# The output projection's gate columns on VectorE: 64 multiplies with running sums instead of TensorE's transposes and products

## What was changed

The 512 x 8 gate columns are made on VectorE. The gate weights are copied to all 128 partitions by two broadcast loads of 1 MB each, into the query buffer's first slot and the part of the stage that the query matrix has left. Then 64 multiplies with running sums, each over 256 of the 512 columns of one chunk of the output matrix with one expert's weights, give the two halves of every dot product; one addition joins them. Ten multiplies are done in a step from step 7 on: four after the split of the turned tile (`x_lo`), three after the keys are read out, three after the keys are mapped. The last four come in step 13. Each writes its products into bank 7. TensorE's transposes and products of the gate columns and ScalarE's four copies go; `gate_columns`, now the column sums alone, stays in step 12. ScalarE's high part and VectorE's low part are read from the new buffer in step 13, as before.

```diff
@@ -6,6 +6,7 @@
 
 
 
+import itertools
 from contextlib import ExitStack
 
 import concourse.bass as bass
@@ -147,6 +148,7 @@
         gw = sa("gw", [P, KC, 2 * E])
         bot = sa("bot", [P, KC])
         gate_sums = sa("gate_sums", [P, 2 * E])
+        wog = sa("wog", [P, 3, KC, E])
         lgx = sa("lgx", [P, NTILES, E])
         lgs = sa("lgs", [P, NTILES, E])
         dm = sa("dm", [P, NT])
@@ -223,7 +225,7 @@
         std_done, shift2_done = n_("std_done"), n_("shift2_done")
         gw_landed, gw_hi, gw_lo = n_("gw_landed"), n_("gw_hi"), n_("gw_lo")
         gwb_done = n_("gwb_done")
-        wot_full, wot_read = n_("wot_full"), n_("wot_read")
+        gw_spread, wog_done = n_("gw_spread"), n_("wog_done")
         wog_full, wog_hi, wog_lo, sums_read = n_("wog_full"), n_("wog_hi"), n_("wog_lo"), n_("sums_read")
         lgs_done = n_("lgs_done")
         half_zeroed, o_zeroed = n_("half_zeroed"), n_("o_zeroed")
@@ -266,7 +268,11 @@
         FRESH = TAIL - OUT
         Z_MOVES = NTILES - NT
         GATES = 9
-        GATE_STEPS = (GATES + 2, GATES + 3)
+        GATE_END = GATES + 4
+        GATE_DOTS = [(c, e, half) for c in range(KC) for e in range(E) for half in range(2)]
+        DOT_STEPS = range(7, GATE_END + 1)
+        DOTS = (4, 3, 3)
+        gw_rows = [qp[:, 0].rearrange("p c (d e) -> p (c d) e", e=E), stage[:, 0].rearrange("p (d e) -> p d e", e=E)]
         LOGITS, GATE_VALUES, CHOICES, COUNTS, POSITIONS, RECORDS = ((0, 0, 1), (1, 1, 2), (1, 1, 3), (2, 2, 4), (2, 2, 5),
                                                                      (2, 2, 6))
         SCATTERS = ((3, 4, 5, 6), (2, 3, 4, 5))
@@ -305,12 +311,6 @@
         def z_cols(v):
 
             return bank[5][:, Z0:Z0 + W] if v < Z_MOVES else bank[3][:, 0:W]
-
-        wot = qp[:, 0]
-
-        def turn_bank(c):
-
-            return bank[(5, 6, 7, 5)[c]]
 
         def quad_tokens(row):
 
@@ -524,6 +524,12 @@
             for t in range(1, STEPS):
                 if t - 1 in range(X_QUADS, NTILES):
                     send_x(t - 1)
+                if t == DOT_STEPS[0] - 1:
+                    sp.wait_ge(st_lo, 6)
+                    for half in range(2):
+                        sp.dma_start(gw_rows[half].rearrange("p d e -> p (d e)"),
+                                     gate_w[D // 2 * half:D // 2 * (half + 1), :].rearrange("d e -> (d e)")
+                                     .partition_broadcast(P)).then_inc(gw_spread, 16)
                 if tile_at(t, -3) is not None:
                     load_x(t + 3)
                 if t == 4:
@@ -927,11 +933,6 @@
                     act.wait_ge(o_full, v - 1)
                 split_hi(src, at_hi[:, v % 2], att_hi_done)
 
-            def gate_turned(c):
-
-                act.wait_ge(wot_full, c + 1)
-                nc.scalar.activation(wot[:, c, :], turn_bank(c)[:], ACT.Copy).then_inc(wot_read, 1)
-
             def normalize_x1(v):
 
                 act.wait_ge(shift2_done, v + 1)
@@ -980,15 +981,9 @@
                     if t == MATRIX_STEPS[m_]:
                         matrix_hi(m_, 0)
                         matrix_hi(m_, 1)
-                if t == GATES:
-                    for c in range(KC - 1):
-                        gate_turned(c)
-                if t == GATES + 1:
-                    gate_turned(KC - 1)
-                if t == GATE_STEPS[-1] + 1:
-                    act.wait_ge(wog_full, 1)
-                    nc.scalar.activation(whi["o"][:, :, D:DE],
-                                         bank[6][:, 0:KC * E].rearrange("p (c e) -> p c e", e=E), ACT.Copy).then_inc(wog_hi, 1)
+                if t == GATE_END:
+                    act.wait_ge(wog_done, len(GATE_DOTS) + 1)
+                    nc.scalar.activation(whi["o"][:, :, D:DE], wog[:, 2], ACT.Copy).then_inc(wog_hi, 1)
                 v = tile_at(t, TURN_A)
                 if v is not None and v >= A_QUADS:
                     act.wait_ge(att_full, v - A_QUADS + 1)
@@ -1449,10 +1444,32 @@
                 dve.wait_ge(x_back, 16 * (v - X_QUADS + 1))
                 quads_turned(x32[:], xn[:, v % 2, :]).then_inc(x_turned, 1)
 
+            dots = iter(enumerate(GATE_DOTS))
+
+            def gate_dots(t, count):
+
+                if t not in DOT_STEPS:
+                    return
+                for k, (c, e, half) in itertools.islice(dots, count):
+                    if k == 0:
+                        dve.wait_ge(gw_spread, 32)
+                    if e == 0 and half == 0 and c % 2 == 0:
+                        dve.wait_ge(st_landed[2 + c // 2], 32)
+                    cols = slice(D // 2 * half, D // 2 * (half + 1))
+                    if k >= 2:
+                        dve.wait_ge(wog_done, k - 1)
+                    ve_.scalar_tensor_tensor(out=bank[7][:, D // 2 * (k % 2):D // 2 * (k % 2 + 1)], in0=matrix_half(3, c // 2)[:, c % 2, cols], scalar=1.0,
+                                             in1=gw_rows[half][:, :, e], op0=ALU.mult, op1=ALU.mult,
+                                             accum_out=wog[:, half, c, e:e + 1]).then_inc(wog_done, 1)
+                if t == GATE_END and count == DOTS[0]:
+                    dve.wait_ge(wog_done, len(GATE_DOTS))
+                    ve_.tensor_tensor(wog[:, 2], wog[:, 0], wog[:, 1], ALU.add).then_inc(wog_done, 1)
+
             for t in range(STEPS):
                 v = tile_at(t, TURN_X)
                 if v is not None and v < X_QUADS:
                     x_lo(bank[0], v)
+                gate_dots(t, DOTS[0])
                 v = tile_at(t, TURN_X)
                 if v is not None and v >= X_QUADS:
                     x_rows_turned(v)
@@ -1465,11 +1482,12 @@
                     dve.wait_ge(small_landed, 80)
                     ve_.tensor_tensor(gw[:, :, E:2 * E], gw[:, :, 0:E], bot[:].unsqueeze(2).to_broadcast([P, KC, E]),
                                       ALU.mult).then_inc(gwb_done, 1)
-                if t == GATE_STEPS[-1] + 1:
+                if t == GATE_END:
                     dve.wait_ge(wog_hi, 1)
-                    ve_.tensor_tensor(wlo["o"][:, :, D:DE], bank[6][:, 0:KC * E].rearrange("p (c e) -> p c e", e=E),
-                                      whi["o"][:, :, D:DE].bitcast(F32), ALU.subtract).then_inc(wog_lo, 1)
-                    ve_.tensor_copy(gate_sums[:], bank[6][:, KC * E:KC * E + 2 * E]).then_inc(sums_read, 1)
+                    ve_.tensor_tensor(wlo["o"][:, :, D:DE], wog[:, 2], whi["o"][:, :, D:DE].bitcast(F32),
+                                      ALU.subtract).then_inc(wog_lo, 1)
+                    dve.wait_ge(wog_full, 1)
+                    ve_.tensor_copy(gate_sums[:], bank[6][:, 0:2 * E]).then_inc(sums_read, 1)
                     dve.wait_ge(sums_read, 1)
                 if t == QUERY - 1:
                     dve.wait_ge(small_landed, 80)
@@ -1492,6 +1510,7 @@
                     if v == 0:
                         dve.wait_ge(small_landed, 80)
                     keys(v)
+                gate_dots(t, DOTS[1])
                 v = tile_at(t, TURN_X)
                 if v is not None and v >= X_QUADS:
                     x_lo(x32, v)
@@ -1507,6 +1526,7 @@
                 v = tile_at(t, VK)
                 if v is not None:
                     keys_mapped(v)
+                gate_dots(t, DOTS[2])
                 v = tile_at(t, TURN_A)
                 if v is not None and v < A_QUADS:
                     a_lo(a32, v)
@@ -1797,26 +1817,11 @@
                 mm_(cum_bank(b)[:, 0:R], upper[:], c2, start=True, stop=True)
                 mm_(cum_bank(b)[:, R:2 * R], ones[:], c2, start=True, stop=True).then_inc(cum_full, 1)
 
-            def gate_turn(c):
-
-                if c == 0:
-                    pe.wait_ge(st_lo, 8)
-                if c == KC - 1:
-                    pe.wait_ge(wot_read, 1)
-                turn(turn_bank(c), matrix_half(3, c // 2)[:, c % 2, :], True).then_inc(wot_full, 1)
-
-            def gate_products(c):
-
-                pe.wait_ge(wot_read, KC)
-                for k in range(KC):
-                    mm_(bank[6][:, E * c:E * (c + 1)], wot[:, c, P * k:P * (k + 1)], gw[:, k, 0:E], start=(k == 0),
-                        stop=(k == KC - 1))
-
             def gate_columns():
 
                 pe.wait_ge(gwb_done, 1)
                 for k in range(KC):
-                    ins = mm_(bank[6][:, KC * E:KC * E + 2 * E], ones[:], gw[:, k, :], start=(k == 0), stop=(k == KC - 1))
+                    ins = mm_(bank[6][:, 0:2 * E], ones[:], gw[:, k, :], start=(k == 0), stop=(k == KC - 1))
                 ins.then_inc(wog_full, 1)
 
             def attention_rows(t):
@@ -1873,19 +1878,12 @@
                     product(pair_v[:, 512:V0 + DE], rows_,
                             lambda k: (whi["v"][:, k, 512 - V0:DE], wlo["v"][:, k, 512 - V0:DE]), KC, first=False,
                             shared=True).then_inc(v_full, 1)
-                if t in GATE_STEPS:
-                    gate_products(2 * GATE_STEPS.index(t))
```

(9 more changed lines are left out.)

## The program it belongs to

```python
# x: 4 x 1024 x 512, float32
x = x + attention(layernorm(x), q_w, q_b, k_w, k_b, v_w, v_b, o_w, o_b)   # linear attention: elu(q)+1, elu(k)+1
x = x + moe(layernorm(x), gating_w, w1, b1, w2, b2)

def moe(x, ...):
    gates = softmax(x_flat @ gating_w)          # 512 x 8
    topk_w, topk_idx = top_k(gates, 2)          # two of 8 experts, capacity 1280
    ...                                          # relu(x w1 + b1) w2 + b2 on each expert's tokens, weighted sum
```

## Where the time went without the edit

| what | value |
|---|---|
| median of 3 runs | 1952.11 us (1950.67 to 1956.21) |
| the profiled execution | 1950.27 us, its span 1948.7 us, granted clock 0.998 |
| TensorE busy | 1924.0 us, 99% |
| VectorE busy | 1018.5 us, 52% |
| ScalarE busy | 631.4 us, 32% |
| chain that ended last | TensorE 96%, VectorE 1%, issue 1% |
| VectorE's read of the accumulator after a multiply with running sum (8 in the stretch from 395 to 450 us) | 83 ns each |

### Profiler output for the unedited kernel

One profiled execution on the slowest core, in us unless ns is written; L12 is line 12 of the kernel. 1 busy time (PEld: TensorE's weight loads), 2 busy tenths in 40 slices (PEclk: granted clock), 3 DMA queues, 4 the chain that ended last, 5 costly groups with the idle time before them and its releaser, 6 DMA issues.

```text
span 1948.7 us, 31017 instructions
## 1 busy us (share of the span) xinstructions
PE 1924.0 (99%) x10114; PEld 1696.3 (87%) x10115; DVE 1018.5 (52%) x1857; ACT 631.4 (32%) x977; POOL 811.7 (42%) x972
## 2 busy tenths in 40 slices
PE   8999999999999999999999999999999999999997
PEld 7899999998898899888888888888888888988996
DVE  5467787868534644464443624544436336345442
ACT  4434444445312422243222312332224224223321
POOL 2122236376654453445444233354434343432532
PEclk9999999999999999999999999999999999999999
DMA  7245455458122511242114303321044044133211
GB/s 181 88 125 165 148 170 150 124 147 244 27 40 65 158 35 32 55 143 58 29 35 125 88 16 86 110 63 27 17 129 108 16 110 123 25 92 106 59 30 24
DMA packets 150990, 174.06 MB, mean 89 GB/s; under 512 B 40366, under 2 KB 94766, under 8 KB 150928
## 3 DMA queue, kind: packets, MB, share of 16 engines
q1 hardware_dynamic: 120560, 134.16, 22.8%
q0 software_dynamic: 30368, 39.11, 11.4%
HBM read 124.33 MB, written 53.11 MB: 91 GB/s over the span
## 4 chain that ended last, share of the span: by engine, by line
PE 96%; DVE 1%; issue 1%; ACT 0%; POOL 0%; DMA 0%; SPq 0%; DVEq 0%; POOLq 0%
PE bank L1673 18%; PE bank L1676 18%; PE bank L1677 18%; PE pair_v L1673 8%; PE pair_v L1676 8%; PE pair_v L1677 8%; PE pair_o L1677 5%; PE pair_o L1673 5%; PE pair_o L1676 5%; PE bank L1847 1%; PE pair_v L1943 1%; PE pair_o L1943 1%; PE bank L1683 1%; DMA stage<-L_attn_v_w_dram 0%; PE pair_o L1847 0%
## 5 line engine op out<-in xcount | busy, mean ns | idle before, releaser
L1166 DVE CAST h_hi<-h 128x512 fp32r<-128x512 f32 x320 | 142.0, 444 | 744.4 <-ACT h L878 744.3
L668 POOL DMA_INDIRECT xg<-normed,quad_rows x304 | 308.6, 1015 | 343.9 <-PE pair_v L1677 256.9
L701 POOL DMA_INDIRECT out_dram<-ys,tab_s x80 | 133.4, 1667 | 397.3 <-DVE ys L1159 354.8
L1676 PE MATMUL bank<-w_lo,h_hi 128*128 128x512 f32 x752 | 295.0, 392 | 0.0
L1673 PE MATMUL bank<-w_hi,h_hi 128*128 128x512 f32 x752 | 294.6, 392 | 0.1
L1677 PE MATMUL bank<-w_hi,h_lo 128*128 128x512 f32 x752 | 294.6, 392 | 0.0
L878 ACT ACTIVATE h<-bank,b_cur 128x512 f32<-128x512 f32 x160 | 110.2, 689 | 499.8 <-PE bank L1677 499.5
L878 ACT ACTIVATE h<-pair_v,b_cur 128x512 f32<-128x512 f32 x160 | 110.3, 689 | 487.7 <-PE pair_v L1677 487.7
L1673 PE MATMUL bank<-et_hi,w_hi 128*128 128x384 f32 (+2 forms) x640 | 227.0, 355 | 3.5 <-DVE et_lo L1148 1.9
L1168 DVE TENSOR_TENSOR h_lo<-h,h_hi 128x512 fp32r<-128x512 f32 x320 | 222.2, 694 | 11.0
L1677 PE MATMUL pair_v<-et_hi,w_lo 128*128 128x384 f32 (+2 forms) x640 | 225.8, 353 | 0.0
(11 more groups left out here) (292 smaller groups left out, 3719.8 us busy)
## 6 DMA issues: line engine op xcount, KB each, us to landing
w_raw<-L_ffn_w_dram SPq DMA_DIRECT2D x128, 512.0 KB, 3.9
xb<-_attn_hidden_states_dram SPq DMA_DIRECT2D x32, 256.0 KB, 3.3
xr<-_attn_hidden_states_dram SPq DMA_DIRECT2D x32, 256.0 KB, 3.6
out_dram<-x SPq DMA_DIRECT2D x32, 256.0 KB, 3.8
normed<-x1n SPq DMA_DIRECT2D x32, 256.0 KB, 4.1
x_quads<-xn SPq DMA_DIRECT2D x21, 256.0 KB, 2.5
xn<-x_quads SPq DMA_DIRECT2D x21, 256.0 KB, 4.0
a_quads<-at SPq DMA_DIRECT2D x21, 256.0 KB, 2.3
```

Of the source, the lines that this page charges most:

```text
L668: nc.gpsimd.indirect_dma_start(out=xg[:, h, P * a:P * (a + 1)], out_offset=None, in_=normed_quads, in_offset=bass.IndirectOffsetOnAxis(ap= ...
L701: nc.gpsimd.indirect_dma_start(out=out, out_offset=bass.IndirectOffsetOnAxis(ap=tab_s[:, h, 0:1].bitcast(I32), axis=0), in_=ys[:, h, :], i ...
L1166: ve_.tensor_copy(h_hi[:, mm % 4, :], h32[:, mm % 2, :]).then_inc(h_split_hi, 1)
L1676: mm_(out_, lh, rl, start=False, stop=False, skip_group_check=shared)
```

## Measured

Slower: a run takes 0.67% more time than it did.

The changed kernel took 1964.22 us (median of 6 runs, 1963.49 to 1966.58), the kernel before, measured beside it, 1951.9 us (6 runs): 1.0067 times as long, 95% interval 1.0057 to 1.0077, or 12.3 us more. The forecast was +4.7 us, with a range up to 1963.5 us.

The account below looks back on a forecast made before the run. TensorE, busy 99% of the span, was taken to bound the kernel: -5.1 + 6.6 + 1.0 + 2.2 = +4.7 us, giving 1956.8 us, 8 times in 10 between 1950.5 and 1963.5 us.

Parts of the forecast that it names:

- 5.1 us come off TensorE's path: On TensorE's chain of waits: 16 transposes, 1.92 us, and sixteen 128x8 products, 3.16 us, are taken away and count in full.
- nothing later gives it back: After the changed steps: the summed +4.7 us stays to the end, as TensorE stays bound.
- A multiply costs 0.53 us: On VectorE: 0.45 us for 256 columns plus 0.08 us for each accumulator read.
- the multiplies ahead of it: Four multiplies, 2.1 us against 0.92 us free, make kt late; TensorE loses about 1.1 us in six steps, 6.6 us.
- the late copies: Gate weights, 2 MB behind the bias load, land near 50.5 us, wanted at 48.3 us: 2.2 us more lost on kt.
- The multiplies behind kp: They lengthen the steps with the output matrix's low half and the batch state by perhaps 0.5 us each, 1 us.
- a sum of waits alone: The whole forecast: -5.1 us removed, +6.6 and +2.2 us on kt, +1.0 us behind kp, giving +4.7 us.

## Review

### Why the prediction was wrong

It had the direction and most of the mechanism; it said +4.7 us, and the kernel took 12.3 us more. The main cause of the outcome is where the multiplies stand and when their weights arrive, more than how much work they are. With the small bias load moved behind the copies of the gate weights the kernel took 1959.27 us instead of 1964.22, and with the front four multiplies also moved ahead of the split of the turned tile, into VectorE's idle time, 1953.84 us. In ratios to the kernel before that is 1.0067, 1.0043 and 1.0017 (1.0007 to 1.0026): about 10 of the 12.3 us, with all 64 multiplies still done. But even then the kernel is 2.8 us slower than the one before: what comes off TensorE's path is used up by waits for the queries, the key-value state and the column sums, 4.6 us, which neither move touched.

- **5.1 us come off TensorE's path, and nothing later gives it back.** Nearly right. With 63 of the 64 multiplies left out, step 13 came 4.7 us earlier than in the kernel before. That nothing later gives it back was wrong by 1.3 us: in step 14 VectorE waited 3.09 us instead of 1.82 for the first attention rows, which come back from DRAM, and 3.4 us were left.
- **A multiply costs 0.53 us.** Right: the first four start 0.54 us apart, and between step 7 and step 13 one multiply takes 0.53 to 0.61 us with its accumulator read, the one that GpSimd held up left aside.
- **kt, the read of the keys, is late by the multiplies ahead of it, 1.1 us in each of six steps, and by the late copies, 2.2 us: 8.8 us.** Right in kind, and in sum partly by luck: TensorE waited 8.9 us for kt, but in five steps, not six, with 1.0 to 1.3 us in each for the multiplies, and VectorE waited 2.76 us for the copies instead of 2.2. In step 9 there was no wait for kt, since the key product there had itself waited 1.7 us for the queries and ended after the multiplies. The late copies were rightly put down to the bias load, but their issue was taken to be near 38.5 us, and their landing near 50.5 us was given without a sum. In fact, with that load of 64 KB in small pieces ahead, the issue of the next input tile took SyncE 6.86 us, and the copies were issued at 43.35 us; with the load moved they were issued at 38.47 (3.8 us earlier, the start of both executions taken into account).
- **The multiplies behind kp, the mapped keys, cost 1 us in two steps.** Mis-sized: 3.0 us. Step 8's low half of the output matrix (two splits, 2.33 us) and step 11's batch state come between kp and the queries, and with three multiplies ahead of them TensorE waited 1.7 us for the queries ahead of step 9's key product, 0.6 us ahead of step 12's, and 0.7 us for the state.
- **The step that failed: a sum of waits alone.** The low clock behind a wait was put at nothing, without a reason: no term priced what a wait does to the work behind it. This is the largest of the missing terms, 3.2 us. After TensorE had waited 4.1 us in step 7, the granted clock fell to its 1.2 GHz level, and eight matmuls started 0.43 us apart instead of 0.23. After waits of 1.3 and 1.7 us in steps 8 and 9 it was low again, for another eight. Each stretch cost 1.6 us. With idle products put into the waits of 4.1 and 1.7 us neither stretch was there, and the kernel took 1961.55 us, 2.7 us less. The Trainium skill, "TensorE: Matmul & The Clock Gate", section "What's actually happening", says that an idle TensorE drops to 1.2 GHz and a busy one runs at 2.4; the trace agrees for step 7, where the granted clock was 0.66 on average in the window from 55 to 60 us, behind the wait. For step 9, with 0.66 from 75 to 80 us, it is not settled (below).
- **Also missing: the end of the gate columns, 1.7 us in step 13.** Four multiplies, one of them held up by GpSimd, stand ahead of the copy of the column sums that attention's first products wait for. With GpSimd's addition held back this wait was 1.1 us shorter, but the kernel took 1964.0 us in its one run, the same as the changed kernel, since in step 14 VectorE waited 3.14 us for the attention rows instead of 1.27.

By the trace up to step 13: 8.9 + 2.3 + 0.7 + 1.7 us of waits, 3.2 us of slow matmuls, less 4.7 us of removed work, is 12.1 us; kt was 12.6 us late there. Of the 7.4 us between this and the forecast of 4.7, the low clock is 3.2 us, the multiplies behind kp 2.0, the end of the gate columns 1.7, the removed work 0.4, and kt 0.1.

How the low clock of step 9 came about is not settled. With the bias load moved the same 1.7 us wait stood there, and the clock stayed at 1.00. It also stayed at 1.00 there in the kernel with GpSimd's addition held back, which up to step 13 does the same work with the same two waits, 1.3 and 1.7 us, and with a low clock in step 7 as well; there all twelve matmuls of step 7 were slow, 2.7 us in place of 3.2 in all. So the second stretch doesn't follow from the waits, or from the first fall, alone, and that the idle products took it away isn't shown by their one trace; what they did for step 7 is.

### What to carry to other kernels

On an engine that is idle for half of the time, work is free only in the gaps where nobody waits for what stands behind it: here 2.2 us of it in a gap of 0.9 us cost most steps the rest, and the same work in a gap of 2.4 us cost nearly nothing. Look which load stands ahead of a new one, and in how small pieces it moves; a small load can hold up the issue of a large one. And price a long wait of TensorE at more than its length: in this kernel the wait of 4.1 us brought 1.6 us of slow matmuls with it, one of 4.2 us in another execution 2.7 us, and 13.6 us of waits in all brought 3.2 us.

### What the runs showed of the hardware

- Idle products in TensorE's waits made the kernel 2.7 us faster, as above.
- A load of 64 KB in small pieces (16769 packets under 512 B from 20 to 70 us with it, 363 without) made the issue of the load behind it on SyncE take 6.86 us instead of 0.33.
- VectorE and GpSimd held each other up when both worked on tiles in SBUF: a 128x256 multiply of two SBUF tiles took 1.78 us instead of 0.65, and the 128x512 addition beside it 1.73 us instead of 1.29. The multiply began at 123.42 us, and the addition ended at 124.65; what is left of the multiply after that is 0.55 us, which is what one multiply usually takes. That fits a multiply that was stopped, not slowed. The Trainium skill, "SBUF — State Buffer", section "Who interferes with whom", says that a VectorE instruction with two SBUF inputs contends with a GpSimd instruction that reads SBUF, and that the contention for the shared ports is an exclusive lock. The trace agrees, both ways: the addition began at 122.92 us, while the multiply before was under way, and took 0.44 us longer than it does alone.
- The read of the accumulator behind a 128x256 multiply shows as 0.12 to 0.18 us, where that in the kernel before took 83 ns; the multiplies still start 0.53 to 0.61 us apart, as the record of the read overlaps that of the next instruction.
